# Second stage of a two-layer convolution rebuilt: two halves of one image on the partitions, fixed places, three adds by one DMA

## The edit

The second stage is written anew; the first keeps its work. The partitions now hold the upper and the lower 56 rows of one image, so a chunk is 8 rows of each half, and an image has 7 chunks. Fourteen chunks (two images) are unrolled in the loop body, so that places are constants. The products have two sets of 9 buffers. One accumulating DMA adds products 0 to 2 to 3 to 5 (three times the bytes of the join before), GpSimd does 5 adds instead of 6, and VectorE's add of the last two products is gone. The residual x is added by two accumulating DMAs from DRAM onto sums that ScalarE has scaled, instead of by VectorE. The filter is normed by VectorE instead of GpSimd. The bias of the filter is a matmul instead of an add. The last convolution puts even and odd columns on the halves of the partitions, so that one matmul uses all 128 columns of the array. The lead is 9 chunks instead of 16. The small matrices of the channel filter are laid out so that one matmul makes it.

```diff
+    HH = H // 2
+    PER = HH // ROWS
+    UNROLL = 2 * PER
+    ITERS = TOTAL // UNROLL
+    LEAD = PER + 2
...
-    RING = 6
-    ADDS = TAPS - 3
-    LEAD = CHUNKS + 2
-    USLOTS = 16
...
+        x1 = sbuf("x1", [128, 2, HH + 2, WP])
...
-        prod = sbuf("prod", [128, RING, ROWS, W])
-        stats = prod[:, :, :, :].rearrange("p a h w -> p (a h w)").rearrange("p (g s) -> p g s", s=6)
+        prod = sbuf("prod", [128, 2, TAPS, ROWS, W])
...
+        xq = sbuf("xq", [128, 2, 2, ROWS, WQ])
...
+        def pipeline(eng, turn):
+            for j in range(-LEAD - 2, UNROLL):
+                turn(0, j)
+            with eng.Fori(1, ITERS - 1) as n:
+                for j in range(UNROLL):
+                    turn(n, j)
+            for j in range(UNROLL + 3):
+                turn(ITERS - 1, j)
...
+            def load(n, j):
+                until(sp, scaled, n, j, 1, -1)
+                img = j // PER
+                for t, (lo, hi) in enumerate(HALVES):
+                    top = t * HH + j % PER * ROWS
+                    sp.dma_start(iin[lo:hi, j % 2], sums[n + img // 2, C * (img % 2):C * (img % 2) + C, top:top + ROWS, :])\
+                        .then_inc(in_loaded[j % 2], 16)
+            def store(n, j):
+                until(sp, fin_ready, n, j, 4, 4)
+                for t, (lo, hi) in enumerate(HALVES):
+                    sp.dma_start(rows_of(out, n, j, t), fin[lo:hi, j % 2]).then_inc(out_stored[j % 2], 16)
+            def turn(n, j):
+                if there(n, j + LEAD + 2):
+                    load(n, j + LEAD + 2)
+                if there(n, j - 3):
+                    store(n, j - 3)
...
-                for i, (dst, a, b, tap, earlier) in enumerate((
-                        (z_, ring[0], ring[1], 1, None), (part_, ring[2], ring[3], 3, None),
-                        (z_, z_, ring[4], 4, 1), (part_, part_, ring[5], 5, 2),
-                        (z_, z_, ring[6], 6, 3), (part_, part_, ring[8], None, 4))):
...
-                pool.dma_start(z[:, s], part[:, :, :], accum_op=ALU.add).then_inc(summed[s], 16)
...
+            def add_x(n, j):
+                until(pool, scaled, n, j, 1, 1)
+                for t, (lo, hi) in enumerate(HALVES):
+                    pool.dma_start(xin[lo:hi, j % 2], rows_of(x, n, j, t), accum_op=ALU.add).then_inc(x_added[j % 2], 16)
+            def fold_six(n, j):
+                until(pool, products, n, j, TAPS, 6)
                 pool.sem_inc(joining)
+                pool.dma_start(prod[:, j % 2, 3:6], prod[:, j % 2, 0:3], accum_op=ALU.add,
+                               max_dma_last_dim=3 * ROWS * W * 2).then_inc(joined[j % 2], 16)
+            def add(dst, a, b):
+                nc.gpsimd.tensor_tensor(dst, a, b, ALU.add).then_inc(added, 1)
+            def fold_last(n, j):
+                p = [prod[:, j % 2, k] for k in range(TAPS)]
+                until(pool, products, n, j, TAPS, 8)
+                add(p[6], p[6], p[7])
+                until(pool, products, n, j, TAPS, 9)
+                until(pool, added, n, j, ADDS, 1)
+                add(p[6], p[6], p[8])
+            def fold_rest(n, j):
+                p = [prod[:, j % 2, k] for k in range(TAPS)]
+                until_of_two(pool, joined, n, j, 16)
+                add(p[3], p[3], p[4])
+                until(pool, added, n, j, ADDS, 2)
+                add(p[5], p[5], p[6])
+                if there(n, j - 2):
+                    until(pool, spread, n, j - 2, 2, 2)
+                until(pool, added, n, j, ADDS, 4)
+                add(z[:, j % 2], p[3], p[5])
+            def turn(n, j):
+                if there(n, j - 1):
+                    fold_rest(n, j - 1)
+                if there(n, j + LEAD + 1):
+                    add_x(n, j + LEAD + 1)
+                if there(n, j):
+                    fold_six(n, j)
+                    fold_last(n, j)
...
+            def scale_sums(n, j):
+                until_of_two(act, in_loaded, n, j, 32)
+                until(act, x1_ready, n, j, 1, -1)
+                nc.scalar.activation(xin[:, j % 2], iin[:, j % 2], ACT.Identity, bias=cl["shift"], scale=cl["A"])\
+                    .then_inc(scaled, 1)
...
+            def negated(n, j):
+                slot, q = place(j)
+                until_of_two(act, x_added, n, j, 32)
+                until(act, products, n, j - UNROLL + 1, TAPS, TAPS)
+                until(act, seeded, n, j - UNROLL, 4, 4)
+                nc.scalar.activation(x1[:, slot, q * ROWS + 1:q * ROWS + ROWS + 1, 1:W + 1], xin[:, j % 2], ACT.Relu,
+                                     bias=P_B2, scale=-1.0).then_inc(relu_done, 1)
...
+            def spread_rows(n, j, half):
+                until(act, leaky_done, n, j, 1, 1)
+                if there(n, j - 2):
+                    until(act, conv1_done, n, j - 2, 2, half + 1)
+                for odd, (lo, hi) in enumerate(HALVES):
+                    i = nc.scalar.activation(xq[lo:hi, half, j % 2, :, QPAD:QPAD + W2],
+                                             z[C * half:C * half + C, j % 2, :, odd:W:2], ACT.Copy)
+                i.then_inc(spread, 1)
+            def finish(n, j, half):
+                until(act, conv1_done, n, j, 2, half + 1)
+                if half == 0 and there(n, j - 2):
+                    until_of_two(act, out_stored, n, j - 2, 32)
+                for odd, (lo, hi) in enumerate(HALVES):
+                    nc.scalar.activation(fin[C * half:C * half + C, j % 2, :, odd:W:2],
+                                         acc[lo:hi, half, 0:ROWS * W2].rearrange("p (r w) -> p r w", r=ROWS), ACT.Copy)\
+                        .then_inc(fin_ready, 1)
+            def seed(n, j, half):
+                slot, q = place(j)
+                until(act, opened, n, j, 2, half + 1)
+                for odd, (lo, hi) in enumerate(HALVES):
+                    nc.scalar.activation(
+                        acc[lo:hi, half, 0:ROWS * W2].rearrange("p (r w) -> p r w", r=ROWS),
+                        x1[C * half:C * half + C, slot, q * ROWS + 1:q * ROWS + ROWS + 1, 1 + odd:W + 1:2], ACT.Identity,
+                        bias=par[C * half:C * half + C, NPAR - 1:NPAR]).then_inc(seeded, 1)
...
+            def prelu(n, j):
+                slot, q = place(j)
+                rows = x1[:, slot, q * ROWS + 1:q * ROWS + ROWS + 1, 1:W + 1]
+                until(dve, relu_done, n, j, 1, 1)
+                nc.vector.scalar_tensor_tensor(rows, rows, cl["rise"], xin[:, j % 2], ALU.mult, ALU.add,
+                                               accum_out=gs[:, slot, q:q + 1]).then_inc(x1_ready, 1)
...
+            def norm_filter(n, j):
+                until(dve, rs_done, n, j, 1, 1)
+                nc.vector.tensor_tensor(u_v, pt_v, trs[:, j % 2].unsqueeze(3).broadcast_to([W, ROWS, 2, TAPS]),
+                                        ALU.mult).then_inc(u_done, 1)
...
+                if there(n, j - 2):
+                    if k < 3:
+                        until_of_two(dve, joined, n, j - 2, 16)
                     else:
+                        until(dve, added, n, j - 2, ADDS, {3: 5, 4: 3, 5: 5, 6: 4, 7: 1, 8: 2}[k])
...
+            def leaky(n, j):
+                until(dve, added, n, j, ADDS, 5)
+                nc.vector.scalar_tensor_tensor(z[:, j % 2], z[:, j % 2], 0.1, z[:, j % 2], ALU.mult, ALU.max)\
                     .then_inc(leaky_done, 1)
...
+            def turn(n, j):
+                a = j + LEAD
+                work, ahead, normed = there(n, j), there(n, a), there(n, a - 1)
+                cf = j % PER == PER - 1 and there(n, j + 1)
+                for k in range(TAPS):
+                    if work:
+                        product(n, j, k)
+                    if k == 0 and normed:
+                        sum_squares(n, a - 1)
+                    if k == 1 and normed:
+                        inverse(n, a - 1)
+                    if k == 2 and normed:
+                        norm_filter(n, a - 1)
+                    if k == 4 and normed:
+                        low_part(n, a - 1)
+                    if k == 5 and ahead:
+                        prelu(n, a)
+                    if k == 6 and a % PER == PER - 1 and ahead:
+                        sum_image(n, a // PER)
+                    if k == 6 and cf:
+                        cf_deviation(n, (j + 1) // PER)
+                    if k == 7 and there(n, j - 1):
+                        leaky(n, j - 1)
...
+            def spatial_rows(n, j, a, b):
+                slot, q = place(j)
+                if a == 0:
+                    until(pe, x1_ready, n, j, 1, 1)
+                    until(pe, lo_done, n, j, 1, 0)
+                    nc.tensor.matmul(pt_rows, ones[:, :], sbwide[0:1, :, :, :].rearrange("p r a k -> p (r a k)"),
+                                     start=True, stop=False)
...
-                    p, img = i // 2, i % 2
-                    src = (xa, xb)[img]
```

(213 more changed lines are left out.)

639 lines of the change are left out of this document (170 added, 469 removed).

## What the kernel has to compute

```python
# layer 0
out = _binary_activation(x + b0)                      # sign
out = conv3x3(out, scale * (2 * (w > 0) - 1))
out = (out - mean) * rsqrt(var + 1e-5) * gamma + beta # over all images
x = prelu(out + x + b1, alpha) + b2
# layer 1
s = filter_norm(einsum('bchw,tc->bthw', x, sw) + sb, axis=1)         # 9 taps
cf = filter_norm((relu(x.mean((2, 3)) @ cw1.T + cb1) @ cw2.T + cb2).reshape(B, C, 9), axis=2)
for idx in range(9):
    i, j = idx // 3, idx % 3
    out = out + xp[:, :, i:i+H, j:j+W] * s[:, idx:idx+1] * cf[:, :, idx, None, None]
a = where(out >= 0, out, 0.1 * out)
return x + conv1x9(a, w2) + b2
```

## The kernel as it stood

| | before |
|---|---|
| median time | 5076.62 us |
| profiled execution | 5076.04 us, span 5074.3 us |
| TensorE (PE) busy | 4541.9 us, 90% |
| VectorE (DVE) busy | 4378.5 us, 86% |
| GpSimd (POOL) busy | 3753.5 us, 74% |
| ScalarE (ACT) busy | 2863.1 us, 56% |
| chain that ended last | PE 53%, DVE 15%, issue 11%, DMA 9%, ACT 6% |

### One profiled run, no edit

How to read it: one execution, slowest core, us unless ns; L and a number is a source line. 1 busy time by engine, 2 the same in 40 slices (tenths; PEclk the granted TensorE clock), 3 DMA queues, 4 the chain that set the end, 5 groups by cost and what they waited for, 6 DMA issues and landing times.

```text
span 5074.3 us, 90116 instructions
## 1 busy us (share of the span) xinstructions
PE 4541.9 (90%) x24518; PEld 2069.2 (41%) x24518; DVE 4378.5 (86%) x5203; ACT 2863.1 (56%) x4517; POOL 3753.5 (74%) x2053
## 2 busy tenths in 40 slices
PE   5888867999999999999999999999999999999998
PEld 2444445343444343444444343434444434344432
DVE  6888877889888888898888988898888898988896
ACT  5999964555555555555555545555555555555443
POOL 2111115888888888888888878888888887888887
PEclk9999976999999999999999999999999999999999
DMA  8887852333233333332332333333323333323222
GB/s 151 241 243 238 242 174 74 85 89 89 76 89 79 86 89 78 87 89 76 89 89 76 88 79 85 88 79 85 89 76 89 87 80 86 85 79 89 62 54 55
DMA packets 189447, 515.36 MB, mean 102 GB/s; under 512 B 35105, under 2 KB 63777, under 8 KB 189409
## 3 DMA queue, kind: packets, MB, share of 16 engines
q1 hardware_dynamic: 141952, 360.03, 21.0%
q0 software_dynamic: 47456, 154.85, 16.7%
HBM read 257.86 MB, written 154.14 MB: 81 GB/s over the span
## 4 chain that ended last, share of the span: by engine, by line
PE 53%; DVE 15%; issue 11%; DMA 9%; ACT 6%; POOL 2%; DVEq 2%; ACTq 1%; SPq 0%; POOLq 0%
PE acc L959 24%; PE wide L936 16%; DVE prod L763 7%; PE pt L914 6%; DVE xin L701 4%; DMA conv_sums<-iin 4%; DMA z<-part 3%; PE pu L925 3%; ACT x L412 2%; PE wide L883 2%; POOL part L368 2%; PE acc L944 2%; DMA xin<-in_x 1%; PE pt L975 1%; ACT fin L502 1%
## 5 line engine op out<-in xcount | busy, mean ns | idle before, releaser
L763 DVE SCALAR_TENSOR_TENSOR prod<-x,cfn,wide 128x896 f32<-128x896 f32 x2016 | 2258.7, 1142 | 312.0 <-PE wide L936 297.4
L959 PE MATMUL acc<-xa,w2t 128*64 128x448 f32 x4480 | 2146.8, 570 | 3.4 <-ACT acc L509 3.4
L959 PE MATMUL acc<-xb,w2t 128*64 128x448 f32 x4480 | 2146.9, 570 | 0.0
L936 PE MATMUL wide<-ut,sel 128*128 128x448 f32 x4032 | 1351.9, 417 | 156.5 <-DVE prod L763 155.7
L368 POOL TENSOR_TENSOR part<-part,prod 128x896 f32<-128x896 f32 x448 | 1115.5, 2490 | 61.7 <-DVE prod L772 61.7
L936 PEld LDWEIGHTS wide<-ut,sel 128*128 128x128 f32 x4032 | 612.3, 191 | 1287.1 <-issue 650.0
L368 POOL TENSOR_TENSOR z<-z,prod 128x896 f32<-128x896 f32 x448 | 1112.0, 2482 | 0.0
L368 POOL TENSOR_TENSOR part<-prod 128x896 f32<-128x896 f32 x224 | 647.3, 2890 | 444.1 <-DMA z<-part 348.4
L883 PE MATMUL wide<-x,y 128*64 128x448 bf16 x5376 | 555.4, 357 | 138.5 <-DVE x L623 134.7
L959 PEld LDWEIGHTS acc<-xa,w2t 128*64 128x64 f32 x4480 | 452.1, 136 | 472.1 <-issue 443.9
L439 ACT ACTIVATE y<-xin,col 128x896 f32<-128x896 f32 x224 | 233.4, 1042 | 662.0 <-DVE xin L701 661.5
(11 more groups left out here) (130 smaller groups left out, 4221.7 us busy)
## 6 DMA issues: line engine op xcount, KB each, us to landing
xin<-in_x SPq DMA_DIRECT2D x448, 224.0 KB, 3.7
xin<-in_x SPq DMA_DIRECT2D x224, 448.0 KB, 4.9
z<-part POOLq DMA_DIRECT2D x224, 448.0 KB, 5.0
out<-fin SPq DMA_DIRECT2D x224, 448.0 KB, 4.6
conv_sums<-iin POOLq DMA_DIRECT2D x224, 224.0 KB, 3.4
iin<-conv_sums SPq DMA_DIRECT2D x224, 224.0 KB, 5.1
fin<-in_L_conv_w SPq DMA_DIRECT2D x2, 144.0 KB, 8.3
z<-in_L_conv_w POOLq DMA_DIRECT2D x2, 144.0 KB, 8.4
```

The source lines that it names most:

```text
L763: nc.vector.scalar_tensor_tensor(prod[:, (TAPS * s + k) % RING], x1[:, n % 2, ds(m * 2 * ROWS + (s * ROWS + k // K), ROWS), k % K:k % K + ...
L936: i = nc.tensor.matmul(wide[:, (TAPS * s + k) % 2, HR * h:HR * h + HR, 0:W], sel[:, k, :], ut[:, s, HR * h:HR * h + HR, :], start=True, st ...
L959: mm = nc.tensor.matmul(acc[C * img:C * img + C, HR * h:HR * h + HR, 0:W], w2t[:, img, p, :], src[:, s, HR * h:HR * h + HR, 2 * p:2 * p + ...
```

## Timing with the edit

Slower: a run takes 4.1% more time than it did.

The changed kernel takes 5329.82 us, the median of four runs (5256.94 to 5375.31), against 5081.31 us before: a ratio of 1.0413, 95% interval 1.0296 to 1.0529. It is slower by about 4%. The profiled execution took 5256.94 us, the shortest of the four.

A forecast was written before the change was run, and what follows sets the result against it. A ring of GpSimd and DMA was to bound the kernel: 11.6 + 7.4 + 1.3 = 20.3 us per chunk. 224 chunks are 4547 us, with about 850 us for the rest 5400 us, range 4820 to 5700 us.

The forecast's parts named there:

- The ring: GpSimd and DMA, per chunk: fold landing 11.6 us, three adds 7.4 us, issues of x 1.3 us, together 20.3 us.
- The sum: Whole kernel: 224 chunks at 20.3 us are 4547 us, plus about 850 us for the rest, makes 5400 us.
- TensorE is left nearly as it is: Last convolution on TensorE: ten concurrent pairs of 448 columns per chunk become ten full matmuls of 448 columns, nearly unchanged.
- The predicted floor of 17.7 us: TensorE, per chunk: by TensorE alone a chunk would take about 17.7 us.
- The way to the other side: Fold DMA: longer packets carry fixed time once, landing under 9 us, ring below TensorE's 17.7 us, total 4840 us; faster: 0.40.

## Looking back

### Why the prediction was right, and where its reasons were not

**The main cause.** In the changed kernel one accumulating DMA adds six products pairwise, 1344 KB, and GpSimd must wait for it, do three adds and issue the adds of x before it can issue the next. That ring, read from the timeline, is 1.1 + 13.5 + 6.2 = 20.8 us per chunk where it binds, longer than the 18.9 us that a chunk took before. With a third of the bytes the kernel took 4884.23 us instead of 5290.09, and with two thirds 4902.56 us (both leave products out of the sum and change nothing else). The last third alone costs 388 us, since only with it is the ring longer than the chunk (with two thirds it is 8.8 + 6.2 + 1.1 = 16.1 us); the wait of GpSimd for the fold goes from 2.0 us to 380 us in 2000 us. With the fold one product smaller the rebuilt kernel is 3% faster than before instead of 4% slower.

**The ring (right).** The prediction named this ring and sized it at 20.3 us: 11.6 us of landing, 7.4 us of adds, 1.3 us of issues. Measured between 2000 and 4000 us: a landing of 12.1 us, adds of 6.2 us and 1.1 us of issues, 19.4 us by medians, and 20.2 us per chunk, where loop boundaries and low clock are in it. Each further product added 2.0 to 3.3 us to the landing (6.8, 8.8, 12.1 us); the prediction had 2.2 to 3.1 us, of which 3.1 us is the queue's time for a join before and 2.2 us stands in no row. The adds were oversized: their mean was 2.5 us in the kernel before and is 2.1 us for the three that follow the landing.

**The sum (right, with a small credit of luck).** 224 chunks at 20.3 us plus 850 us made 5400 us; 5329.82 us were measured. In the profiled run, 224 chunks at 19.8 us leave 5255 - 4435 = 820 us for the rest. The luck is that errors cancelled: the landing was 0.5 us longer than forecast, the adds 1.2 us and the issues 0.2 us shorter, and chunks with a lowered clock, which the prediction did not have, filled the gap from 19.4 us.

**"TensorE is left nearly as it is" (wrong).** The prediction counted columns: ten pairs of 448 against ten matmuls of 448. The chain shows 1.51 us per tap before and 1.15 us after, both at the full clock. With each of these matmuls split again into two of 64 columns of the array, a tap of the changed kernel took 1.50 us and the kernel 5733.33 us, 443 us more, in part by a clock that fell to 0.80 between 2000 and 4000 us. So the conversion to full-width matmuls is a real gain of about 3.2 us of TensorE per chunk at the full clock. The predicted floor of 17.7 us met the observed one, 17.5 us at the full clock with a fold of one product, for the wrong reason: there the chain runs through TensorE (54%), ScalarE (12%, above all the spreading and the finish) and VectorE (10%, above all the leaky and the products), and TensorE waits 1.1 us for VectorE's PReLU once in a chunk (109 waits, 116.1 us in 2000 us).

**The way to the other side (did not happen, and could have been read off).** It held that packets three times as long would carry the fixed time once. The packets were not three times as long: the fold itself sets `max_dma_last_dim=3 * ROWS * W * 2`, that is 5376, and the trace has two packets of 5376 bytes for each row of 10752 bytes. A row of two products (7168 bytes) went as two packets of 3584 bytes, a row of one (3584 bytes) as one. So the software queue had 111712 packets with two products as with three, and 83040 with one. Nor was there much fixed time to save: the software queue's packets of 3584 bytes took 0.29 us in the median, those of 5376 bytes with three products 0.42 us, nearly as their bytes. The queue's time per chunk grew in even steps, 5.4, 7.8, 10.4 us, though the second step added bytes and no packets. The Trainium skill, page "DMA: Bandwidth & Descriptors", section "SDMA does more than copy", states a largest count of 2048 elements for the accumulate unit of trn2. Packets of 5376 bytes are 1344 elements and stay below it, and no run here shows that limit.

**The clock (not foreseen, cause open).** The granted clock went from 0.97 to 0.88 over the run: of the second stage, 1068 of 4423 us ran at 1.2 GHz, against 126 of 4225 us before and 547 of 4051 us with a fold of one product (clock 0.93). Between 2000 and 4000 us, 59 of 69 drops followed within 8 us on an idle stretch of TensorE of 1 us or more, which a moment picked at random did in 42% of cases. With the last convolution in pairs of 64 columns the clock is 0.83, although TensorE is then 96% busy, and of 90 drops one followed on such a stretch. With a fold of one product, spreading the small matmuls of the spatial filter over three taps gave 0.92 to 0.94; grouping them behind two taps in the kernel before gave 0.965. The Trainium skill, page "TensorE: Matmul & The Clock Gate", section "HAM oscillation — how this bites in real kernels", has waits of TensorE as the reason for repeated drops. The rise from 0.88 to 0.93 when the waits for the fold went is in its sense; the kernel in pairs, with the fewest waits and the lowest clock, is against its being all.

No run separates the clock from the ring, but the traces allow an estimate. Of 120 chunks in the middle of the run, 35 passed wholly at the full clock with three products and took 19.1 us, near the ring's 19.4 us; with one product there were 76 such chunks, of 17.6 us. So the ring needs no low clock to bind. Chunks touched by low clock took 20.5 us (85 of them) against 19.6 us (44). Of the 1.8 us per chunk between the two kernels, about 1.1 us is thus that chunks of either kind are longer, and about 0.7 us that more of them meet the low clock.

**The order of issue (a wrong repair).** Issuing the fold ahead of x took 5387.23 us. The fold landed 1.2 us sooner and the adds of x 6.7 us later, and ScalarE waited for them. It shows that the two share one queue, and that the order decides which of them pays.

### What to carry to other kernels

When work moves from an engine to a DMA that the same engine later waits for, add up the whole ring (issue, landing, what must follow, the issues before the next one), and compare it with the period of the loop, not with the engine's busy time: here the busy shares of TensorE, VectorE and GpSimd all fell while the kernel lost 4%. Such a cost has a threshold; measure it at two sizes before judging it, since two thirds of the bytes were almost free. And before a transfer is moved ahead of another in one queue, ask who waits for the one that now stands behind.

### What the runs showed of the hardware

- A tap (two matmuls that spread the filter and one piece of the last convolution) with two float32 matmuls of 64 columns of the array each, side by side, takes 1.50 us; with one matmul of 128 columns and the same data it takes 1.15 us, both at 2.4 GHz. The matmul after the pair is slower too (0.60 instead of 0.40 us on the chain), so part of the price shows in the neighbour.
- An accumulating DMA inside SBUF costs about 2.5 us of all 16 engines per 448 KB (the steps 5.4, 7.8, 10.4 us per chunk). The time goes nearly by the bytes: 0.29 us for a packet of 3584 bytes, 0.42 us for one of 5376.
- At the end of a loop body of fourteen turns the engines pause with no wait that the profile shows. The chain of the changed kernel at such a boundary:

```profile
3001.27 0.60 ACT xq L482
3001.87 4.78 issue
3006.65 0.05 ACTq L197
```

The pause of 4.8 us does not all reach the time: the chunk at the boundary took 23.0 us against 19.8 us for the others (14 boundaries), and with a fold of one product 19.2 against 18.3 us. The kernel before lost more at each change of the image pair, as often: 25.1 instead of 18.6 us. So about 3 us per boundary, some 50 us in all, went in favour of the changed kernel there.
